# Two mixture-of-experts layers: routing split into stages that run inside attention's steps and the expert steps

### What is the reference?

```python
# layer 0
x = x + attention(layernorm(x), ctx)                # 16 heads of 8, causal
t = layernorm(x)
logits = silu(t @ rw1 + rb1) @ rw2 + rb2            # 8 experts
w = softmax(top-2 of logits)
x = x + t + sum_e w_e * (silu(t @ ew1_e + eb1_e) @ ew2_e + eb2_e)
# layer 1
x = x + attention(layernorm(x), ctx)                # 16 heads, rotary, no mask
t = layernorm(x)
logits = unit(t) @ unit(sim) - sigmoid(gates)       # 16 experts
w = softmax over logits > 0, or over the top 2 where none is
q, k, v = (sum_e w_e * (t @ P_e) for P in (q_proj, k_proj, v_proj))
o = softmax(q k^T / sqrt(128)) v                    # within a batch
x = x + sum_e w_e * (o @ o_proj_e)
```

### What was edited?

The route phases are gone. A `Router` object holds the semaphores and runs routing in thirteen thin stages, each for one group of four batches or, from FIRST to SHARE, for one half of eight. Tables say at which step each stage runs: groups 0 and 1 (and the first half's top two) inside attention's steps 6 to 17, groups 2 and 3 and the second half inside the first 35 of the 64 expert steps. The statistics of each batch are taken in attention right after its residual. All attention steps and expert steps are unrolled. In layer 0 all weights are split in attention's steps 5 to 12, in eight chunks; in layer 1 six chunks of sixteen are split there and ten in the first expert group. The projections of layer 1 are loaded in attention 1's steps 0 to 3, no longer in attention 0. Attention turns its result in the PV bank in place of TQ, and the routing stages use TQ. Layer 0's exp is a power on GpSimd. Buffers get deeper: `z` 8 (before 4 and 6), `hw` 4 (before 2), rows weighed 4 steps ahead (before 3), three WB banks in experts 0 (before 2). In experts 1 the output units have two banks until the last group (before 3), since the routing uses the third.

The core of the diff (in attention, on VectorE and TensorE; ScalarE and GpSimd have hooks of the same form):

```diff
+              (k.bkv[:, 128:256], everywhere("bv"))] + own[1]]
...
+    k.weight_loads = [len(later[0]), 4]
 
...
-    one_each += [[(dst, src, k.weights_in[1])] for dst, src in later[1]]
-    k.load_at = dict(zip((0, 1, 2, 3, B - 4, B - 3, B - 2), [small] + one_each))
+    k.load_at = dict(zip((0, 1, 2), [small] + one_each))
...
@@ -287,13 +297,16 @@
 
     def steps(eng, step):
 
-        for b in range(-1, KD):
+        for b in range(-1, B + 2):
             step(b, b % KD)
-        with eng.Fori(1, B // KD - 1) as i:
-            for m in range(KD):
-                step(i * KD + m, m)
-        for b in range(B - KD, B + 2):
-            step(b, b % KD)
...
                     dve.wait_ge(slot0_r, b + 1)
                     dve.tensor_tensor(slot[:, :, 1], k.negm[:, par, :], r2(slot[:, :, 0]), ALU.subtract)\
                        .then_inc(slot_r, 1)
+                for i, stage in routed(b):
+                    if stage == LOGITS:
+                        route_dve(dve, r, i, stage)
...
                     xt = tile_of(k.x, t)
                     dve.tensor_tensor(xt, IN[:, 128:256], xt, ALU.add).then_inc(res_r, 1)
+                if isin(t - 1):
+                    dve.wait_ge(res_r, t)
+                    batch_stats(dve, r, t - 1)
+                if b == 4 and n == 0:
+                    rows = lambda first: k.ident[:, first:first + E0].unsqueeze(2).broadcast_to([128, E0, 128])
+                    dve.tensor_tensor(k.sel0[:], rows(0), rows(E0), ALU.add).then_inc(sel_r, 1)
+                if b == 5:
+                    dve.memset(r2(k.wpad[:]) if n == 0 else k.wpad[:], 0.0).then_inc(r.padded, 1)
+                for i, stage in routed(b):
+                    if stage != LOGITS:
+                        route_dve(dve, r, i, stage)
                 if isinstance(b, int) and b == -1:
...
 
                     pe.wait_ge(pvc_r, t + 1)
+                    for q in range(QUADS):
+                        mm = pe.transpose(PV[:, q * S:q * S + S], k.pve[:, par, q * S:q * S + S], k.ident[:])
+                    mm.then_inc(otr_r, 1)
+                for i, stage in routed(b):
                     if isin(b):
                         pe.wait_ge(q1_r, b + 1)
-                    for q in range(QUADS):
-                        mm = pe.transpose(TQ[:, q * S:q * S + S], k.pve[:, par, q * S:q * S + S], k.ident[:])
-                    mm.then_inc(otr_r, 1)
+                    route_pe(pe, r, i, stage)
                 if isin(p):
                     pe.wait_ge(kpad_r, 2 * (p + 1))
...
-                    if isin(t):
-                        pe.wait_ge(on_r, t + 1)
+                    if isin(b):
+                        pe.wait_ge(q1_r, b + 1)
+                    for i, stage in routed(b):
+                        slot_read(pe, r, i, stage)
                     turn(pe, TQ, k.qpad[pp], k.identr, qtr_r)
             steps(pe, step)
+            route_pe(pe, r, 0, ROWS)
 
...
-def route(nc, k, n):
...
-RING, Z1, AHEAD, OQ = 8, 6, 3, 4
+RING, Z1, AHEAD, OQ = 8, 8, 4, 4
```

The new functions, cut:

```diff
+def route_dve(dve, r, i, stage):
+
+    k, n, E = r.k, r.n, r.E
+    link = lambda ins: r.link(dve, ins)
+    if stage == NORM:
+        dve.wait_ge(r.rstd, i + 1)
+        after(dve, r.tt, GT * i)
+        for t in range(GT):
+            b = i * GT + t
+            dve.tensor_scalar(k.tn[:, t, :], k.x[:, b, :], k.mv16[:, b, 0:1], k.rstd16[:, b:b + 1],
+                              ALU.subtract, ALU.mult).then_inc(r.t, 1)
+    if stage == UP and n == 0:
...
+        if n:
+            link(dve.tensor_tensor(lg, lg, every(k.sig[:]), ALU.subtract))
+        link(dve.tensor_reduce(top, lg, AX.X, ALU.max))
...
+        link(dve.tensor_tensor(sel, back, wide(first), ALU.is_equal))
+    if stage == SECOND:
+        link(dve.scalar_tensor_tensor(best, sel, -3e38, lg, ALU.mult, ALU.add))
+        link(dve.tensor_reduce(second, best, AX.X, ALU.max))
+        link(dve.tensor_tensor(tmp, best, wide(second), ALU.is_equal))
+    if stage == SECOND_ONE:
+        link(dve.tensor_tensor(tmp, tmp, back, ALU.mult))
+        link(dve.tensor_reduce(first, tmp, AX.X, ALU.max))
+        link(dve.tensor_tensor(tmp, back, wide(first), ALU.is_equal))
+        if n:
+            link(dve.tensor_tensor(sel, sel, tmp, ALU.add))
+        else:
+            dve.tensor_tensor(first, second, top, ALU.subtract).then_inc(r.for_exp, 1)
+    if stage == MASK and n:
+        link(dve.tensor_scalar(none, top, 0.0, None, ALU.is_le))
+        link(dve.tensor_tensor(sel, sel, wide(none), ALU.mult))
+        link(dve.tensor_scalar(tmp, lg, 0.0, None, ALU.is_gt))
+        link(dve.tensor_tensor(sel, sel, tmp, ALU.add))
+        link(dve.tensor_scalar(lg, lg, 0.0, None, ALU.max))
...
+            link(dve.tensor_reduce(den, ex, AX.X, ALU.add))
+            link(dve.reciprocal(den, den))
+            link(dve.tensor_tensor(ex, ex, wide(den), ALU.mult))
+            dve.tensor_copy(k.wpad[:, :, 0:E], ex).then_inc(r.wpad, 1)
+        else:
+            link(dve.tensor_scalar(den, first, 1.0, None, ALU.add))
+            link(dve.reciprocal(den, den))
+            link(dve.tensor_tensor(second, first, den, ALU.mult))
+            link(dve.tensor_tensor(ex, sel, wide(den), ALU.mult))
+            link(dve.tensor_tensor(tmp, tmp, wide(second), ALU.mult))
+            link(dve.tensor_tensor(ex, ex, tmp, ALU.add))
+            link(dve.tensor_copy(k.wpad[:, :, 0:E], ex))
+            dve.tensor_tensor(k.wpad[:, :, E:2 * E], ex, r2(k.wpad[:, :, 0:E]), ALU.subtract).then_inc(r.wpad, 1)
+
...
+def route_act(act, r, i, stage):
+
+    k, n = r.k, r.n
+    if stage == TURN:
+        act.wait_ge(r.tt, GT * (i + 1))
+        if n == 0:
+            after(act, r.hr, i)
+            after(act, r.tl, i)
+        act.activation(k.tT[i if n else 0][:], r.TR[:], ACT.Copy).then_inc(r.ttc, 1)
+        if n == 0:
+            act.activation(k.th[i][:], r.TR[:], ACT.Copy).then_inc(r.th, 1)
+    if stage == UP and n == 0:
+        act.wait_ge(r.hr, i + 1)
+        after(act, r.lg, GT * i)
+        act.activation(k.silu[:], r.LG[:], ACT.Silu, bias=k.rb1[:]).then_inc(r.hrc, 1)
+    if stage == EXP and n:
+        act.wait_ge(r.for_exp, i + 1)
+        ex = k.ex[:, half(i), :]
+        act.activation(ex, ex, ACT.Exp).then_inc(r.exped, 1)
+    if stage == ROWS:
+        act.wait_ge(r.turned, i + 1)
+        act.activation(k.wT[i][:], r.TR[:], ACT.Copy).then_inc(r.out, 1)
+
...
+def route_pe(pe, r, i, stage):
+
+    k, n, E = r.k, r.n, r.E
+    if stage == TURN:
+        for t in range(GT):
+            pe.wait_ge(r.t, i * GT + t + 1)
+            pe.transpose(r.TR[:, t * S:t * S + S], k.tn[:, t, :], k.ident[:]).then_inc(r.tt, 1)
+    if stage == UP and n == 0:
+        pe.wait_ge(r.ttc, i + 1)
+        after(pe, r.lgc, i)
+        pe.matmul(r.LG[:], k.rw1[:], k.tT[0][:], start=True, stop=True).then_inc(r.hr, 1)
+    if stage == LOGITS:
+        pe.wait_ge(r.ttc if n else r.hrc, i + 1)
+        rows = k.tT[i] if n else k.silu
+        for t in range(GT):
+            pe.matmul(r.LG[:, t * E:(t + 1) * E], rows[:, t * S:t * S + S], k.sn[:] if n else k.rw2[:], start=True, stop=True)\
+              .then_inc(r.lg, 1)
+    if stage == ROWS:
+        pe.wait_ge(r.wpad, i // 2 + 1)
+        for t in range(GT):
+            at, w = r.TR[:, t * S:t * S + S], k.wpad[:, i % 2 * GT + t, :]
+            if n:
+                mm = pe.transpose(at, w, k.ident[:])
+            else:
+                mm = pe.matmul(at, w, k.identr[:], start=True, stop=True)
+        mm.then_inc(r.turned, 1)
+
...
+IN_ATTENTION = (
+    {6: ((0, RSTD),), 7: ((0, NORM),), 8: ((0, TURN),), 9: ((0, UP),), 10: ((0, LOGITS), (1, RSTD)), 11: ((1, NORM),),
+     12: ((1, TURN),), 13: ((1, UP),), 14: ((1, LOGITS),), 15: ((0, FIRST), (0, FIRST_ONE)),
+     16: ((0, SECOND), (0, SECOND_ONE), (0, EXP)), 17: ((0, SHARE),)},
+    {6: ((0, RSTD),), 7: ((0, NORM),), 8: ((0, TURN),), 9: ((0, LOGITS),), 10: ((1, RSTD),), 11: ((1, NORM),),
+     12: ((1, TURN),), 13: ((1, LOGITS),), 14: ((0, FIRST), (0, FIRST_ONE)), 15: ((0, SECOND), (0, SECOND_ONE)),
+     16: ((0, MASK),), 17: ((0, EXP), (0, SHARE))})
+IN_FFN0 = (
+    {0: ((2, RSTD),), 2: ((1, ROWS), (2, NORM)), 5: ((2, TURN),), 7: ((2, UP), (3, RSTD)), 9: ((2, LOGITS), (3, NORM)),
+     12: ((3, TURN),), 14: ((3, UP),)},
+    {0: ((3, LOGITS),), 2: ((1, FIRST),), 3: ((1, FIRST_ONE),), 4: ((1, SECOND),), 5: ((1, SECOND_ONE), (1, EXP)),
+     9: ((1, SHARE),), 12: ((2, ROWS),)},
+    {2: ((3, ROWS),)}, {}, {})
+IN_FFN1 = (
+    {0: ((2, RSTD),), 1: ((1, ROWS), (2, NORM)), 3: ((2, TURN),), 5: ((2, LOGITS), (3, RSTD)), 7: ((3, NORM),),
+     9: ((3, TURN),), 11: ((3, LOGITS),), 12: ((1, FIRST),), 13: ((1, FIRST_ONE),), 14: ((1, SECOND),), 15: ((1, SECOND_ONE),)},
+    {1: ((1, MASK),), 2: ((1, EXP),), 4: ((1, SHARE),), 6: ((2, ROWS),), 9: ((3, ROWS),)},
+    {}, {}, {})
+SPLIT_AT = (5, 6, 7, 8, 9, 10, 11, 12)
+CHUNK, FOUR, BY_POOL_FIRST = 2, 4, 2
+LATE_LOW_AT = (4, 5, 6, 7, 8, 9, 12, 13, 14, 15)
```

(181 more changed lines are left out.)

514 lines of the change are left out of this document (232 added, 282 removed).

### Where does the old version spend its time?

The page is one execution under the profiler, slowest core; times in us unless marked ns, Lnnn a source line. Parts: engine busy times, 40 slices in busy tenths (PEclk is TensorE's granted clock), DMA queues, the critical chain, the costliest instruction groups (busy, mean ns, idle before and its releaser), DMA issues. The chain is left out here.

```text
span 777.6 us, 12923 instructions
## 1 busy us (share of the span) xinstructions
PE 607.9 (78%) x3539; PEld 456.5 (59%) x3554; DVE 434.5 (56%) x1018; ACT 367.1 (47%) x766; POOL 411.6 (53%) x636
## 2 busy tenths in 40 slices
PE   1689899863599999768888888441599999999854
PEld 0466666631467877446666665241387878878642
DVE  2557676529534444366767675437363566566455
ACT  1256666533477777425656566511233344344421
POOL 2346666427257877654545452293364556566332
PEclk9889999965689999857979899655799999999977
DMA  3363234500000000012222222000643322320000
GB/s 85 78 201 95 73 78 133 172 15 1 0 1 0 2 0 0 7 34 59 72 57 71 64 66 55 11 0 2 195 136 95 109 73 66 120 78 31 1 14 14
DMA packets 55941, 45.93 MB, mean 59 GB/s; under 512 B 7296, under 2 KB 46224, under 8 KB 54992
## 3 DMA queue, kind: packets, MB, share of 16 engines
q1 hardware_dynamic: 55888, 45.30, 20.5%
HBM read 27.32 MB, written 1.18 MB: 37 GB/s over the span
## 5 line engine op out<-in xcount | busy, mean ns | idle before, releaser
L1087 POOL TENSOR_TENSOR z_low<-hw,z_high 128x512 fp32r<-128x512 f32 x64 | 82.2, 1295 | 86.1 <-ACT z_high L1169 81.1
L923 POOL TENSOR_TENSOR z_low<-hw,z_high 128x512 fp32r<-128x512 f32 x64 | 82.7, 1293 | 34.7 <-ACT z_high L961 32.8
L447 DVE TENSOR_REDUCE negm<-bank 128x4 f32<-128x512 f32 x128 | 82.4, 683 | 16.4 <-PE bank L519 15.4
L1169 ACT ACTIVATE z_high<-hw 128x512 fp32r<-128x512 f32 x64 | 40.1, 635 | 101.3 <-DVE hw L1121 98.7
L896 PE MATMUL bank<-z_high,proj_high 128*128 128x512 f32 x192 | 77.6, 404 | 12.4 <-POOL z_low L1087 9.6
L392 ACT ACTIVATE pt<-bank 128x512 f32<-128x512 f32 x128 | 69.8, 595 | 33.7 <-PE bank L526 33.4
L950 DVE TENSOR_TENSOR hw<-hs,bank 128x512 f32<-128x512 f32 x64 | 44.0, 688 | 64.6 <-POOL z_low L923 47.7
L897 PE MATMUL bank<-z_high,proj_low 128*128 128x512 f32 x192 | 76.9, 400 | 0.0
L1121 DVE TENSOR_TENSOR hw<-tT,wb 128x512 f32<-128x512 f32 x64 | 57.2, 919 | 33.5 <-POOL z_low L1087 19.3
L898 PE MATMUL bank<-z_low,proj_high 128*128 128x512 f32 x192 | 75.5, 393 | 0.0
L526 PE MATMUL bank<-q2exp,kd 128*128 128x512 f32 x128 | 56.0, 490 | 18.2 <-ACT pt L392 10.5
(11 more groups left out here) (205 smaller groups left out, 1424.4 us busy)
## 6 DMA issues: line engine op xcount, KB each, us to landing
wb<-wrows SPq DMA_DIRECT2D x64, 256.0 KB, 3.4
kexp<-kd SPq DMA_DIRECT2D x128, 64.0 KB, 2.1
q2exp<-q SPq DMA_DIRECT2D x128, 64.0 KB, 2.1
proj<-in_proj SPq DMA_DIRECT2D x3, 1024.0 KB, 5.3
ctxc<-in_ctxT SPq DMA_DIRECT2D x32, 64.0 KB, 2.0
ew<-in_ew SPq DMA_DIRECT2D x2, 1024.0 KB
x_res<-in_x SPq DMA_DIRECT2D x1, 1024.0 KB, 4.9
proj_o<-in_proj SPq DMA_DIRECT2D x1, 1024.0 KB, 5.8
```

The source lines that it names most:

```text
L447: dve.tensor_reduce(k.negm[:, par, PER * q:PER * q + PER], SC[q % 2][:].rearrange("p (h s) -> p h s", s=S), AX.X, ALU.max, negate=True).th ...
L923: eng.tensor_tensor(k.zl[v % Z][:], k.hw[v % 2][:], r2(k.zh[v % Z][:]), ALU.subtract).then_inc(low_r, 1)
L1087: pool.tensor_tensor(k.zl[v % Z][:], k.hw[v % 2][:], r2(k.zh[v % Z][:]), ALU.subtract).then_inc(low_r, 1)
```

### How long did it take before?

| | us |
|---|---|
| median of 3 timed runs | 779.02 (777.1 to 783.38) |
| profiled execution, its own time | 779.61 |
| its span in the trace | 777.6 |
| PE busy | 607.9 (78%) |
| PEld busy | 456.5 (59%) |
| DVE busy | 434.5 (56%) |
| POOL busy | 411.6 (53%) |
| ACT busy | 367.1 (47%) |

### Faster or slower?

New time over old: 0.9724, so faster.

The kernel after takes 757.91 us (median of 4 runs, 755.2 to 758.59); the kernel before took 778.06 us beside it (4 runs, 776.19 to 783.38). The ratio is 0.9724, 95% interval 0.9669 to 0.9778: about 2.8% faster. The profiled execution has a span of 755.8 us (before: 777.6).

A forecast was written before the change was run, and what follows sets the result against it. Outside routing TensorE was taken as the limit, with routing's two stretches wholly on the path to the end. The sum was 779 - 76 + 30 - 3 = 730, stated as 733 us, range 712 to 757.

The forecast's parts named there:

- The two pauses between attention and experts: Routing stretches of 42.7 us (layer 0) and 55.3 us (layer 1) shrink to 9 and 13; about 76 us go.
- TensorE's own share of the returned time: Routing's TensorE work moves into stages where TensorE is nearly full: 8 us per layer, 16 in all, come back.
- what the other engines give back: VectorE links, ScalarE table changes and GpSimd's weight split, inside steps with waiting engines, return 7 us per layer, 14 in all.
- a higher clock: Experts that start without a pause find a higher clock and loops are gone: 3 us taken off.
- The rival for a slower kernel: Inserted stages stall in-order engines: 38 attention steps, each 2.4 us longer, cost 91 us, giving about 794; slower had chance 0.04.

### Where the prediction was right and where it was wrong

- **The two pauses between attention and experts.** The prediction read 42.7 and 55.3 us of them, left 9 and 13, and had 76 us go. It was 84.1: counted from attention's last output projection to the experts' first matmul, the pauses fell from 44.4 and 58.6 to 6.5 and 12.4 us. That step was right, and on the low side.
- **TensorE's own share of the returned time.** 16 us were forecast; the matmuls that moved are about 18 us at full clock (an estimate: the 35.3 us that they took in the pauses, at the mean clocks of 0.58 and 0.54 there, less what stayed). Right.
- **The step that failed: what the other engines give back.** The forecast put 14 us, 7 per layer, for VectorE's links, table loads and the weight split inside steps whose engines wait for each other, and took 3 us off for a higher clock, so 11 us in all. In the trace the attention and expert stages of both layers grew by 62.1 us, of which 44 are not the 18 us of moved matmuls. The growth is 21.2 us of TensorE's idle time and 40.9 us of its busy time; the part of the busy time that is not moved matmuls is mostly clock, 39 us more at half speed, worth up to 20. The terms of the forecast add up to 730 us, and it said 733; 757.9 was measured (ratio 0.9724, interval 0.9669 to 0.9778), just above the range (712 to 757).
- **The main cause of the measured outcome.** The change took 84 us of pauses out, and 62 us came back. The moved work stands in queues that run in order, in front of operations that TensorE needs in the same step. For 35 of the 62 us, runs name the work: the weight split (27) and the table loads (8). With the weight split ahead of the expert phases (which made the pauses 27.4 us longer) attention of layer 1 took 125.1 and not 139.8 us, and layer 1's first expert group 42.7 and not 54.9. With a copy in place of the router's SiLU, and so without four table loads, layer 0's attention took 124.4 and not 132.5 us; with its code unchanged it took 132.5 to 138.1. For the split, one run shows that the waits for it cost this and not its operations themselves, in 17 of the 27 us: with the weights' low halves subtracted one step after their high halves were copied, and nothing left out (ten of them on VectorE in place of GpSimd), the kernel took 742.3 us and not 757.9. Attention of layer 1 went from 139.8 to 128.8 us, at a clock of 0.95 and not 0.87, with the same busy times on VectorE and GpSimd; the first expert group took 47.3 us, against 52.9 with the ten on VectorE in the same step as the copies.
- **The clock had the wrong sign in the stages.** The forecast argued that experts that start without a pause run at a higher clock. The long pauses at half clock did go, and the mean clock of the whole execution rose from 0.875 to 0.895. But inside the full stages short waits of 1.7 to 3 us were followed by half clock: in layer 1's attention the mean fell from 0.92 to 0.87, in the first expert group after it from 0.94 to 0.87. The rows of the kernel before that the forecast used showed full stages at 0.98 and 1.00, and so did not show what a wait would cost there.
- **The rival for a slower kernel**, that each inserted stage stalls the engines of its step (38 attention steps, 2.4 us each, 91 us), had the mechanism. Its size was too large for attention, whose two stages grew by 22.8 us together; the experts, which it left out, grew more (39.3 us).
- **Open.** The other 27 of the 62 us. Without the routing of the last two groups layer 0's experts took 111.6 and not 126.1 us, but that leaves out work and waits together; how much of these 14.5 us is wait is not shown. Moving the turns of that routing later removed 2.9 us of the stage and brought a new wait of 5.1 us for the shares. The last group of layer 0's experts is 3.3 us longer (31.50 to 34.82), in every kernel with seven trailing down steps in place of four; no run took that back alone. Nor did a run take back the deeper buffers, the unrolled loops or the later load of the projections.

### What carries over to other kernels?

When serial work is spread over the idle slots of other engines, price it by what stands behind it in each engine's queue in that step, and not by busy time: give each piece a step between the operation that makes its input and the one that uses it, and keep a function that changes ScalarE's table away from a loop that needs the other table. A stage that keeps TensorE at full clock can pay for a short wait twice: here eight turns took 1.95 us after a wait of 1.67 us, and 1.11 us in the same step after a wait of 0.16. So the mean clock of a stage is to be read beside its busy share before work is moved into it.

### What did the hardware show?

A VectorE operation with all its inputs ready was held for the length of a GpSimd operation. In the kernel before, four norms of 128x128 took 1.11 us together, and one took 4.55 us beside GpSimd's subtraction of 4.49 us that had begun 0.03 us earlier:

```profile
176.99 1.11 DVE L750 TENSOR_SCALAR t<-x_res,mv,rstd 128x128 f32<-128x128 f32 x4 [0.54 <-POOL rstd L713]
...
182.77 4.55 DVE L750 TENSOR_SCALAR t<-x_res,mv,rstd 128x128 f32<-128x128 f32 x1 [0.54 <-POOL rstd L713]
```

```profile
182.74 4.49 POOL L728 TENSOR_TENSOR ew_low<-ew,ew_high 128x2048 fp32r<-128x2048 f32 x1
```

In the kernel after, the norms in layer 0's experts took 1.25 us each (2.51 us for two), beside subtractions of 1.24 us on GpSimd. The Trainium skill has a rule for this on the page "SBUF — State Buffer", section "Who interferes with whom": when a VectorE instruction in a mode that uses both port pairs meets one of GpSimd, the one that issues first has the shared pair for its whole length and the other is blocked; `tensor_scalar`, the norm's operation, is one that can enter such a mode. The trace agrees, with 4.55 us for an operation that took 0.28 in the group of four.

A change of ScalarE's function in attention cost two table loads of 1.28 us each. The Trainium skill gives about 1283 ns for one (page "ScalarE: Activation LUTs", section "What ACT_TABLE_LOAD costs"); the trace agrees. With the router's SiLU replaced by a copy, and so two pairs of loads fewer, layer 0's attention was 8.1 us shorter, some 4 us for a pair.

GpSimd's power of 128 x 4 values took 1.03 us in layer 1's attention and 2.77 and 2.16 us in the experts for operands of the same shape; why is not settled by any run.
